# A new order of work in the opening of a batched graph kernel: filler matmuls, one low half on GpSimd, split row sums

### What does this kernel compute?

```python
h = jnp.maximum(_layernorm(x, axis=-1), 0.0)        # x: (32, 256, 1024)
# inside the graph part, per batch, nodes along the last axis of h:
fv = h.mean(over the 256 rows)                      # 1024 values
nf = fv / norm(fv); sim = nf outer nf
A = ones at the top 9 of each row of sim, the first left out, symmetric, diagonal 1
g = relu((A / deg) @ (h.T @ adj.T) + b1)
g = (A / deg) @ (g @ adj.T) + b2
out = x + g.T
```

### What was edited?

In the opening only: TensorE gets 46 and 14 more matmuls that nobody reads, and the row sums of batches 0 and 3 are split in a part for the high halves and one for the low halves, with other work in between. The low half of batch 0's first 128 rows goes from VectorE to GpSimd. The lists of ScalarE, GpSimd and VectorE are put in another order. The loop's orders stay.

```diff
--- before.py
+++ after.py
@@ -510,11 +510,11 @@
             def opening():
                 one, two = Step(-2), Step(0)
                 norm_h(one, 2, 0)
+                norm_h(one, 2, 1)
                 high_h(one, 2, 0)
-                norm_h(one, 2, 1)
                 norm_h(one, 3, 0)
+                norm_h(one, 3, 1)
                 high_h(one, 3, 0)
-                norm_h(one, 3, 1)
                 high_h(one, 3, 1)
                 act.wait_ge(consts_loaded, 48)
                 nc.scalar.activation(w_hi[:], w_t[:], ACT.Copy).then_inc(w_ready, 1)
@@ -523,29 +523,29 @@
                 high_h(two, 2, 0)
                 norm_h(two, 2, 1)
                 high_h(two, 2, 1)
+                norm_h(two, 3, 0)
+                norm_h(two, 3, 1)
                 count_positive(two, 0)
-                norm_h(two, 3, 0)
                 high_h(two, 3, 0)
-                norm_h(two, 3, 1)
                 high_h(two, 3, 1)
+                relu_half(two, 0, 0)
+                relu_tops(two, 0)
+                relu_half(two, 0, 1)
                 act.wait_ge(consts_done, 5)
                 small_r8(two, 0)
-                relu_half(two, 0, 0)
-                relu_tops(two, 0)
                 high_r(two, 0, 0)
                 copy_sums(two, 2)
-                relu_half(two, 0, 1)
+                high_r(two, 0, 1)
                 relu_tops(two, 1)
-                high_r(two, 0, 1)
                 relu_half(two, 1, 0)
+                norm_h(two, 4, 0)
                 high_r(two, 1, 0)
+                fix_cols(two, 0)
                 relu_half(two, 1, 1)
-                norm_h(two, 4, 0)
+                high_h(two, 4, 0)
+                norm_h(two, 4, 1)
                 high_r(two, 1, 1)
-                norm_h(two, 4, 1)
-                high_h(two, 4, 0)
                 high_h(two, 4, 1)
-                fix_cols(two, 0)
                 fix_cols(two, 1)
 
             opening()
@@ -579,6 +579,12 @@
                 pool.wait_ge(q["first_eps"], b + 1)
                 nc.gpsimd.tensor_tensor(rstd[:, g, e:e + 1], var_eps[:, e:e + 1], minus_half[:, e:e + 1], ALU.pow
                                         ).then_inc(q["first_pow"], 1)
+
+            def first_low(b, c):
+
+                pool.wait_ge(q["h_hi_ready"], C * b + c + 1)
+                nc.gpsimd.tensor_tensor(h_lo[:, b, c], h_f[:, b, c], h_hi[:, b, c].bitcast(F32), ALU.subtract
+                                        ).then_inc(q["h_lo_pool"], 1)
 
             def power(s, off):
 
@@ -643,6 +649,7 @@
                 one, two = Step(-2), Step(0)
                 first_power(0)
                 first_power(1)
+                first_low(0, 0)
                 first_power(2)
                 pool.wait_ge(w_ready, 1)
                 nc.gpsimd.tensor_tensor(w_lo[:], w_t[:], w_hi[:].bitcast(F32), ALU.subtract).then_inc(w_ready, 1)
@@ -651,8 +658,8 @@
                 low_h(two, 2, 0)
                 gather(one, 2)
                 low_h(two, 3, 1)
+                power(two, 4)
                 keep_flag(two, 0)
-                power(two, 4)
                 gather(two, 2)
 
             def closing(s):
@@ -906,6 +913,8 @@
             def first_low(b, c):
 
                 dve.wait_ge(q["h_hi_ready"], C * b + c + 1)
+                if c == b % 2:
+                    dve.wait_ge(q["h_lo_pool"], b)
                 nc.vector.tensor_tensor(h_lo[:, b, c], h_f[:, b, c], h_hi[:, b, c].bitcast(F32), ALU.subtract
                                         ).then_inc(q["h_lo_pool" if c == b % 2 else "h_lo_vec"], 1)
 
@@ -920,15 +929,14 @@
                 bn(zero, 5, 1)
                 bn_end(zero, 5)
                 first_variance(1)
-                first_low(0, 0)
+                first_shift(1)
                 first_high(0, 1)
-                first_shift(1)
                 bn(one, 4, 0)
+                bn(one, 4, 1)
                 bias_parts()
+                bn_end(one, 4)
                 first_low(0, 1)
-                bn(one, 4, 1)
                 first_low(1, 0)
-                bn_end(one, 4)
                 first_low(1, 1)
                 first_variance(2)
                 bn(one, 5, 0)
@@ -941,33 +949,33 @@
                 top_rest(one, 2)
                 top_next(one, 2)
                 top_find(one, 2)
+                top_clamp(one, 2)
                 first_shift(3)
-                top_clamp(one, 2)
                 low_h(two, 2, 1)
                 bn(two, 4, 0)
                 bn(two, 4, 1)
+                sum_top(two, 0)
+                bn(two, 5, 0)
+                small_vectors(two, 0)
+                bn(two, 5, 1)
                 bn_end(two, 4)
-                sum_top(two, 0)
+                bn_end(two, 5)
                 low_h(two, 3, 0)
-                small_vectors(two, 0)
-                bn(two, 5, 0)
-                bn(two, 5, 1)
+                variance(two, 4)
                 bn(two, 6, 0)
-                bn_end(two, 5)
+                fix(two, 0)
                 low_r(two, 0, 0)
                 top_first(two, 2)
-                variance(two, 4)
                 top_drop(two, 2)
+                shift(two, 4)
                 top_rest(two, 2)
-                low_r(two, 0, 1)
                 top_next(two, 2)
-                shift(two, 4)
                 top_find(two, 2)
                 top_clamp(two, 2)
-                low_r(two, 1, 0)
-                fix(two, 0)
+                low_r(two, 0, 1)
                 fix(two, 1)
                 out_half(two, 0, 0)
+                low_r(two, 1, 0)
 
             def pair(s):
                 bn(s, 4, 1)
@@ -1105,18 +1113,20 @@
                                                 start=(c == 0), stop=(c == C - 1))
                 last.then_inc(q["top_ready"], 1)
 
-            def sums(s, off):
+            def sums(s, off, parts=(0, 1)):
 
                 if not s.has(off, B):
                     return
                 e, sl = (s.k + off) % 2, (s.k + off) % HS
-                if e == 0 and s.has(off - 2, B):
+                if e == 0 and s.has(off - 2, B) and 0 in parts:
                     pe.wait_ge(q["fv_copied"], s.pair(off - 2, plus=1))
                 pe.wait_ge(q["h_hi_ready"], s.val(C, off, C))
                 summed = s.has(off - HS, B)
                 rows = [h_hi[:, sl, c] for c in range(C)]
                 rows += [lo_sum[e][:]] if summed else [h_lo[:, sl, c] for c in range(C)]
                 for n, y in enumerate(rows):
+                    if n // C not in parts:
+                        continue
                     if n == C and summed:
                         pe.wait_ge(q["lo_summed"], s.val(1, off, -LOOP0 - 1))
                     elif n == C:
@@ -1126,7 +1136,7 @@
                         last = nc.tensor.matmul(ps_fv[0:ROWS, nh * HALF:(nh + 1) * HALF], pick_row[:, e, :],
                                                 y[:, nh * HALF:(nh + 1) * HALF],
                                                 start=(e == 0 and n == 0), stop=(e == 1 and n == len(rows) - 1))
-                if e == 1:
+                if e == 1 and 1 in parts:
                     last.then_inc(q["fv_ready"], 1)
 
             def keep_busy(count):
@@ -1138,7 +1148,11 @@
                 one, two = Step(-2), Step(0)
                 pe.wait_ge(consts_done, 1)
                 keep_busy(90)
-                sums(one, 2)
+                pe.wait_ge(q["h_made"], 1)
+                keep_busy(46)
+                sums(one, 2, [0])
+                keep_busy(14)
+                sums(one, 2, [1])
                 sums(one, 3)
                 keep_busy(60)
                 pe.wait_ge(consts_loaded, 48)
@@ -1147,8 +1161,9 @@
                 first_product(two, 0, 1)
                 sums(two, 2)
                 top_product(two, 0)
-                sums(two, 3)
+                sums(two, 3, [0])
                 first_product(two, 1, 0)
+                sums(two, 3, [1])
                 first_product(two, 1, 1)
                 second_product(two, 0, 0)
                 second_product(two, 0, 1)
```

### Where does the old version spend its time?

One profiled execution on the slowest core, in us unless ns is written; L12 is line 12 of the kernel. 1 busy time (PEld: TensorE's weight loads), 2 busy tenths in 40 slices (PEclk: granted clock), 3 DMA queues, 4 the chain that ended last, 5 costly groups with the idle time before them and its releaser, 6 DMA issues.

```text
span 442.0 us, 7913 instructions
## 1 busy us (share of the span) xinstructions
PE 427.5 (97%) x2022; PEld 342.2 (77%) x2022; DVE 407.8 (92%) x690; ACT 351.7 (80%) x689; POOL 192.2 (43%) x582
## 2 busy tenths in 40 slices
PE   6798999999999999999999999999999999999996
PEld 6386778688787878878787887878788787878884
DVE  6989999999999999999999999999999999878454
ACT  3699978879798897979799797969979796994550
POOL 1243453625545452544554353464445346443112
PEclk9599999999999999999999999999999999999999
DMA  8910025264372627245270725427162632212225
GB/s 318 411 62 2 1 92 195 96 212 170 122 260 95 199 88 285 95 172 208 95 270 28 271 95 205 175 96 283 42 246 92 234 147 96 96 76 116 96 95 195
DMA packets 18346, 67.75 MB, mean 153 GB/s; under 512 B 1424, under 2 KB 1808, under 8 KB 18320
## 3 DMA queue, kind: packets, MB, share of 16 engines
q1 hardware_dynamic: 18320, 67.44, 41.5%
HBM read 33.88 MB, written 33.55 MB: 153 GB/s over the span
## 4 chain that ended last, share of the span: by engine, by line
PE 80%; DVE 9%; DMA 4%; issue 4%; ACT 2%; POOL 0%; DVEq 0%; POOLq 0%; SPq 0%; ACTq 0%
PE ps_main L1032 68%; PE ps_fv L1126 9%; DVE stats L721 3%; PE ps_top L1103 3%; DMA x_sb<-x_in 2%; DMA out<-x_sb 1%; DVE h_lo L809 1%; ACT h_f L413 1%; DVE lo_sum L828 1%; ACT h_hi L423 1%; PE ps_main L1043 1%; PE ps_fv L1032 1%; DVE found L698 1%; DVE sim_rest L687 1%; DVE top L693 1%
## 5 line engine op out<-in xcount | busy, mean ns | idle before, releaser
L472 ACT ACTIVATE r_f<-ps_main,relu_bias 128x1024 f32<-128x1024 f32 x64 | 71.3, 1114 | 51.3 <-PE ps_main L1032 46.1
L573 POOL TENSOR_TENSOR h_lo<-h_f,h_hi 128x1024 fp32r<-128x1024 f32 x30 | 76.6, 2553 | 63.4 <-ACT h_hi L423 63.2
L797 DVE SCALAR_TENSOR_TENSOR x_sb<-ps_main,bias,x_sb 128x1024 f32<-128x1024 f32 x62 | 78.9, 1274 | 7.5 <-PE ps_main L1032 6.1
L413 ACT ACTIVATE h_f<-x_sb,neg_mr,rstd 128x1024 f32<-128x1024 f32 x64 | 78.9, 1235 | 8.2 <-DVE neg_mr L740 8.2
L817 DVE SCALAR_TENSOR_TENSOR r_lo<-r_f,r,r_hi 128x1024 fp32r<-128x1024 f32 x64 | 81.9, 1279 | 0.5 <-ACT r_hi L482 0.3
L721 DVE BATCH_NORM_STATS2 stats<-x_sb 128x6 f32<-128x512 f32 x128 | 79.0, 676 | 2.8 <-DMA x_sb<-x_in 2.8
L1032 PE MATMUL ps_main<-h_hi,w_lo 128*128 128x512 f32 x256 | 80.4, 395 | 0.7 <-DVE x_sb L797 0.7
L1032 PE MATMUL ps_main<-h_hi,w_hi 128*128 128x512 f32 x256 | 79.2, 391 | 0.0
L600 POOL TENSOR_TENSOR cols<-h_hi,h_lo 128x2 f32 x256 | 41.3, 203 | 83.2 <-issue 48.5
L1032 PE MATMUL ps_main<-r_hi,w_lo 128*128 128x512 f32 x248 | 76.9, 391 | 0.0
L1032 PE MATMUL ps_main<-r_hi,w_hi 128*128 128x512 f32 x248 | 76.5, 390 | 0.0
(11 more groups left out here) (79 smaller groups left out, 492.6 us busy)
## 6 DMA issues: line engine op xcount, KB each, us to landing
x_sb<-x_in SPq DMA_DIRECT2D x30, 1024.0 KB, 5.1
out<-x_sb SPq DMA_DIRECT2D x30, 1024.0 KB, 4.3
x_sb<-x_in SPq DMA_DIRECT2D x4, 512.0 KB, 4.8
out<-x_sb SPq DMA_DIRECT2D x3, 512.0 KB, 2.7
out<-x_sb SPq DMA_DIRECT2D x2, 256.0 KB, 3.1
w_t<-w_t_in SPq DMA_DIRECT2D x1, 256.0 KB, 8.2
ident<-ident_in SPq DMA_DIRECT2D x1, 64.0 KB, 16.9
bias<-b_in SPq DMA_DIRECT2D x2, 1.0 KB, 7.8
```

Source lines behind the costliest of these rows:

```text
L413: nc.scalar.activation(h_f[:, bb % HS, c], x_sb[:, bb % XS, c], ACT.Relu, bias=neg_mr[:, g, e, c:c + 1], scale=rstd[:, g, e, c:c + 1], acc ...
L472: nc.scalar.activation(r_f[:, e, m], ps_main[:, m * N:(m + 1) * N], ACT.Relu, bias=relu_bias[:, g, m, e:e + 1], scale=1.0 / DEG ** 2, accu ...
L573: nc.gpsimd.tensor_tensor(h_lo[:, bb % HS, c], h_f[:, bb % HS, c], h_hi[:, bb % HS, c].bitcast(F32), ALU.subtract).then_inc(q["h_lo_pool"], 1)
L797: nc.vector.scalar_tensor_tensor(out=part, in0=half, scalar=bias2[:, m:m + 1], in1=part, op0=ALU.add, op1=ALU.add).then_inc(q["out_done"], 1)
```

### How long did it take before?

| what | value |
|---|---|
| median time | 444.16 us (443.65 to 444.4) |
| profiled execution | 443.83 us, its span 442.0 us |
| PE busy | 427.5 us (97%) |
| DVE, ACT, POOL busy | 407.8, 351.7, 192.2 us |
| 12 matmuls of a first product at 25.5 us | to 28.2 us |
| 4 matmuls L1126 at 13.26 us, and at 31.10 us | 1.97 us, and 1.09 us |
| search of the first pair, L677 to L704 | 23.09 to 29.58 us |
| copy of the second pair's sums, L391 | 38.33 us, for 1.02 us |
| PE's waits from 25 to 62 us | 1.4, 0.7, 0.6, 0.4 us |

### Did it help?

Run time went up by 0.79%.

The changed kernel took 447.09 us (median of 7 executions, 446.3 to 449.61) beside 444.16 us of the kernel before on the same chip (443.38 to 444.84). The ratio is 1.0079, 95% interval 1.0054 to 1.0103: slower by 2.9 us. The profiled execution took 448.53 us with a span of 446.7 us, so its span is longer than that of a typical execution; the kernel before had 443.83 us and 442.0 us.

The account below looks back on a forecast made before the run. TensorE, over 97% busy after the opening, was taken to set the pace, so loop entry decides. Early gains and larger late losses put entry some 1.1 us later: 445.2 us forecast, range 443.4 to 447.0.

Parts of the forecast that it names:

- The early gain: Opening, first pair: row maxima start near 22.3 instead of 23.1 us; the shift releasing batch 3's norm comes 0.6 us earlier.
- the first pair's sums: Opening on TensorE: with the clock up, they end where VectorE's last low half lets them, near 21.1 us.
- The clock: Opening on TensorE: matmuls without use should keep up the granted clock, which had fallen to mean 0.82, then 0.50.
- The fall in a wait: Opening: the clock falls while TensorE waits for the sums' low half, giving 447 us; no separate chance given.
- The late loss: Late opening: later sums copy and low half of r put loop entry near 51.1 us, some 1.1 us later overall.
- the count of signs: VectorE: 1.04 us plus 0.18 read, between batch 3's norms and high halves, which end near 34.7 instead of 34.1 us.
- the first product ran ahead of the sums' last part: TensorE: 2.7 us product before 1.0 us of sums; their copy ends near 40.7 instead of 39.35 us.
- the low half of r behind the search: VectorE: 5.9 us search goes first; this half ends near 47.9 us, while the second product wants it at about 45.7 us.
- One to one into the end: Whole kernel: the change is worth its shift of TensorE's loop entry, from 49.88 to near 51.1 us, some 1.1 us.

Follow-up runs that it names:

- early half: Changed kernel up to the loop's first product, lists of the kernel before from there: 444.75 us; with GpSimd's first low half also waiting for VectorE's cast, 443.33 us.
- the kernel with the raised wait: Changed kernel with GpSimd's first low half waiting for the cast of the second high half instead of the first: 445.72 us, ratio 1.0029.
- the late orders alone: Kernel before up to the first product, from there the change's lists and batch 3's split sums: 445.67 us, ratio 1.0037.

### Why was the prediction wrong?

The change made the kernel slower by 2.9 us, from 444.16 to 447.09 us. 445.2 us had been forecast, with an upper bound of 447.0 us: the direction held, and the size was off by more than half. The main cause of the outcome is the new order of the late opening. With the lists behind the first product put back alone, the changed kernel took 444.75 us instead of 447.09 us; the same step, with the overlap named next out of the way, went from 445.72 to 443.33 us. That is 2.3 and 2.4 us (2.1 and 2.2 us with each kernel taken against the one before on its own chip). The second cause is an overlap of GpSimd and VectorE at 12.8 us. With GpSimd's low half made to wait for VectorE's cast, and nothing else changed, the kernel took 445.72 us, 1.4 us less (1.1 us against the one before on its own chip). In the few executions with the clock granted in full the two causes weigh about the same, 2.1 and 2.2 us. The whole early half, its gain and its overlap together, cost 0.9 us of median.

**The early gain, forecast as 0.8 us: this is the step that failed.** A gain of 0.8 us was forecast and a loss of 0.9 us measured; the 1.7 us between them are most of the 1.9 us between 445.2 and 447.09 us. It was said that VectorE's high half of batch 0 still ends near 13.1 us, and that the first pair's sums end near 21.1 us. The cast was priced at its duration before, 0.69 us. But the change put GpSimd's low half on the same start signal, and both instructions read and write tiles of 128x1024. The cast then took 2.88 us and ended at 15.68 us, after GpSimd's 2.36 us. In the kernel with the raised wait it took 0.69 us. This fits an engine that stands until the other has ended, then does its own work. The Trainium skill, page "SBUF — State Buffer", section "SBUF: two separate sides", says it of GpSimd and a VectorE operation that needs both port pairs: the pair that the two engines share is "an exclusive lock, not a bandwidth split", and who starts first has it for the whole instruction. The trace agrees: GpSimd began 0.03 us ahead, and VectorE ended 0.55 us behind it. So the early half, which without the overlap took 443.33 us against 443.74 us before, took 444.75 us with it, against 443.89 us. In the traces the first pair's row maximum began at 23.09 us before the change, at 24.10 us in the early half with the overlap and at 22.00 us in the early half without: a gain of 1.1 us became a loss of 1.0 us. (22.3 us had been forecast, so without the overlap this step would have come true.) In the medians the difference between the two is 1.4 us and not 2.1 us. The two traced executions themselves lie further apart than the medians (445.05 and 442.65 us), and the two kernels' executions with the clock granted in full differ by 1.8 us; the rest wasn't settled.

**The clock.** It was forecast to stay up with the filler matmuls, which nobody reads. From 9.1 to 18.2 us it did in the profiled execution, at 1.00 instead of 0.82 and 0.50 in the kernel before. In the profiled execution it fell to the 1.2 GHz level for part of 18 to 25 us, after TensorE had stood for 2.1 and 2.25 us around the sums of the stretched cast; four matmuls of the sums took 1.78 us, not the 1.09 us of the upper level. It fell again between 38 and 44 us. The fall in a wait had been named, at 447 us, as the way to a worse time, and that is near the median. But it isn't shown to be the reason: executions of the changed kernel with the clock granted in full still took 446.3 and 446.5 us. With enough fillers to hold the clock until 50 us the kernel took 447.46 us, no less; the clock then fell behind the later waits. In the profiled execution of the changed kernel the two falls cost 2.3 to 2.4 us up to the second pair's row maximum: set against the trace with more fillers, which kept 1.00 there, it took 1.0 us more from the cast to the first row maximum and 1.4 us more from the first to the second. That execution took 448.53 us, 2.0 to 2.2 us more than those at full clock. In the median of 447.09 us the falls weigh less: the two full-clock executions would put it at some 0.7 us, which is an estimate and not settled.

**The late loss, forecast as about 2 us at the loop's entry: near in size, wrong in mechanism.** The late orders cost 2.3 to 2.4 us with the early half in place, and 1.8 us alone (445.67 us against 443.89 us). The steps came as forecast: the count of signs stood between batch 3's norms and its high halves (34.66 us, 1.04 us), the first product ran ahead of the sums' last part, and TensorE waited 2.15 us for the low half of r behind the search. The forecast took this last wait for the price. With that low half moved back ahead of the search's second maximum the wait was gone and the kernel took 447.2 us, nothing less. Its loop was entered at 51.77 instead of 55.94 us, of which 2.7 us were there before the search began, as that execution was the shorter one. TensorE then waited for relu halves instead.

The reason is VectorE's stretch from the second pair's row maximum to the bias that releases the loop's first relu: 14.4 us before, 14.45 us in the changed kernel, 14.9 us with the low half moved back. Where it keeps that length, the end is set by when the second pair's sums are copied. It doesn't always keep it: with the late orders alone, and in the changed kernel with more fillers, the clock fell behind the wait for the low half, and the stretch took 15.9 us, 2.0 us of it VectorE's waits for TensorE. So in these traces the wait cost nothing while the clock held, and 1.5 us where it fell.

The other part is a later row maximum. Between the row maxima of the two pairs lay 16.8 us before and 17.9 us with the late orders alone; with the early half in place it was 17.0 us with the lists of before and 18.3 us with the changed ones at full clock (the forecast's own times give some 18.5 us). So 1.1 to 1.3 us are lost there. That the count of signs and the product ahead of the sums make them up is argued from the order of the rows; neither was undone by itself. With the late orders alone TensorE went from that product at 38.10 us straight to the sums' last part, whose inputs had been ready for 0.4 us, and the row maximum began 0.14 us after the copy had ended. The forecast hadn't seen that the late orders also let VectorE's low half of batch 3 run beside GpSimd's, which makes it 2.19 us long instead of 1.22 us; it was hidden behind that product here, and was not undone by itself either.

**One to one into the end.** The loop's entry was taken as worth its full shift. It moved by 6.1 us in the profiled executions, the last product by 4.8 us. The second loop turn took 1 us longer in the kernel before (small products 26.5 us apart) than in the changed one (25.5 us); TensorE waited 0.4 us for a sum in it, and what makes the rest isn't shown. The entry is a poor measure in the other direction too: with the low half of r moved back it lay only 1.9 us behind that of the kernel before, and the same execution was 2.6 us longer.

### What carries over to other kernels?

When work goes from VectorE to GpSimd, look at what VectorE does at that very moment. If it is an instruction like this cast, price it at GpSimd's duration plus its own (2.36 and 0.69 us here, 2.88 us measured). Two instructions that wait for the same start signal, as here, meet every time: they did in all four traces that had them. With GpSimd's released one step later both kept their times. And before a wait of TensorE is called the price of an order, find the engine that is nearly without idle time from the late input to the next release: if its stretch keeps its length, moving a piece inside it only moves the wait. Then look at the clock behind the wait, as a fall there can lengthen that stretch. Last, compare traces of executions of like length: here one trace was 1.4 us above its kernel's median, and its rows moved by more than the change explains.

### What did the runs show of the hardware?

A cast of 128x1024 fp32 on VectorE took 0.69 us alone and 2.88 to 2.92 us in every trace in which GpSimd's tensor_tensor of 2.36 to 2.40 us had begun 0.03 us earlier. In the other order, with GpSimd's begun 0.09 us after the cast had ended, both kept their times (0.69 and 2.40 us). Four pieces of VectorE's statistics beside that GpSimd instruction took 2.46 us, as without it.

VectorE's subtraction of two such tiles, 1.22 us alone, took 2.17 to 2.19 us in the five kernels with the late orders, where it began 1.3 us after a GpSimd subtraction of 2.38 to 2.40 us, and ended 1.1 us behind it. In the three kernels with the lists of before VectorE began 0.6 us first and kept 1.22 us, while GpSimd's took 2.85 to 2.87 us.

Keeping TensorE at work on matmuls that nobody reads held the clock only until some later wait. The traces show it fall in or behind waits of 2.1 to 2.25 us, but not each time: the early half alone had waits of 2.0 and 2.2 us ahead of 20 us and kept 1.00 until 38 us, then fell (mean 0.72 from 38 to 44 us) behind a wait of 1.4 us, at which the kernel before had kept 1.00. The same lists gave mean clocks of 0.99 to 1.00 in different executions and times up to 3.3 us apart (446.3 to 449.61 us), while those of the kernel before lay within 1.5 us.
